# Attention with FFN on eight cores: maxima of four units spread through memory, first queries in float32, the end's quantising steps by halves

### Which function is being tuned?

```python
def ref(x, w_q, b_q, w_k, b_k, w_v, b_v, w_o, b_o, w_ffn):   # x: 2048 x 256, 16 heads of 128
    h = layernorm(x)
    q, k, v = (heads(h @ w + b) for w, b in ((w_q, b_q), (w_k, b_k), (w_v, b_v)))
    logits = q @ k.T / sqrt(128), causal mask
    x = x + softmax(logits) @ v @ w_o + b_o
    h = layernorm(x)
    # fp8 e4m3 quantise and dequantise per block of 128, of rows and of weights
    return x + dequantised(h) @ dequantised(w_ffn).T
```

### What does the change do?

- The maxima of units 1 to 4 (in their order) go to all partitions by a store of `row_max` to a row in device memory and a broadcast load into the buffer `max_moved`, instead of TensorE's four transposes into `max_rows`. The turned maxima of these units are taken with another stride, so that the store is in the order of the columns. The buffer `sum_row` is gone, its copies go to `largest`.
- The first pair of heads' queries are made by four float32 matmuls from unsplit rows (`own_whole`, one more ScalarE copy) and unsplit weights, instead of 12 fp32r matmuls from split ones. Tile 0 isn't split any more.
- At the end, each quantising step from the block maximum on is done for the 128 columns of each half separately, each with its own semaphore, and the transposes wait for their own half.
- All orders are rewritten (ScalarE's is cut here; one of the warm-up groups of 8 transposes moves ahead of the own rows' transposes).

```diff
--- before.py
+++ after.py
@@ -76,6 +76,17 @@
 MOVED = UNITS - 2
+
+MAX_MOVED = (1, 2, 3, 4)
+N_MAX_MOVED = len(MAX_MOVED)
+MAX_SPREAD = [(v,) for v in range(UNITS) if v not in MAX_MOVED]
+
+
+def spread_before(v):
+
+    return sum(u < v for u, in MAX_SPREAD)
+
+
 TURNED = [(v,) for v in range(MOVED, UNITS)]
@@ -97,7 +108,7 @@
 WHOLE = (0,1,3,5,7)
-SPLIT = [(n,) for n, (kind, k) in enumerate(TILES) if kind == "q" or k not in WHOLE]
+SPLIT = [(n,) for n, (kind, k) in enumerate(TILES) if n > 0 and (kind == "q" or k not in WHOLE)]
 LATE = [("v", k) for k in range(PAIRS)] + [("o", k) for k in range(PAIRS)]
@@ -116,12 +127,13 @@
 FP8_STEPS = 8
-ROW_STEPS = 9
+ROW_STEPS = 10
+WHOLE_STEPS = 3
 ROOT_STEPS = 5
...
 PE_KINDS = {"i": [(k,) for k in range(len(WARM_MORE))], "o": [()], "q": ALL_PAIRS, "u": KEYED, "x": ALL_GROUPS, "S": ALL_FILLS, "t": ALL_UNITS,
-            "m": ALL_UNITS, "V": ALL_FILLS, "r": TURNED, "b": TURNED, "a": ALL_PAIRS, "p": PROJECTED, "w": [()], "z": ROW_TILES, "f": ROW_TILES}
-ACT_KINDS = {"d": [(k,) for k in range(NORMS)], "G": HI_ON_ACT, "X": LATE_HI_ON_ACT, "h": NORM_ON_ACT, "o": [()], "q": SPLIT_PAIRS, "u": KEYED,
+            "m": MAX_SPREAD, "V": ALL_FILLS, "r": TURNED, "b": TURNED, "a": ALL_PAIRS, "p": PROJECTED, "w": [()], "z": ROW_TILES, "f": ROW_TILES}
+ACT_KINDS = {"d": [(k,) for k in range(NORMS)], "G": HI_ON_ACT, "X": LATE_HI_ON_ACT, "h": NORM_ON_ACT, "O": [()], "o": [()], "q": SPLIT_PAIRS, "u": KEYED,
              "x": ALL_GROUPS, "C": ALL_FILLS, "E": ALL_FILLS, "H": ALL_FILLS, "s": TURNED, "c": EXTRACTED, "b": TURNED,
@@ -131,18 +143,18 @@
-PE_ORDER = ("ioiiqquuquuquuquuquuxquuquuxuuxxSSSSSSSSSStSmxSSxSSxSSxSVStSVmSSSVVSVVVVtSSSSVmVSSVSVVSSVSSVSVVVtSSS"
-            "VmSVVVVVtSSSVSVVSSSSmSVVVVVVSSSSVSStVVSmVSVVVSSSVSSVVVVSSSSSVSSVSVtVmVVVVVSSVVtVVVVVVVVVmVVVVVVrVbwa"
-            "rabaaaaaappppppppppppppppzifzf")
...
-DVE_ORDER = ("nloqquunquuqluuquuqnuulquuqxuuxuYuxxMMnMMnMMMMltMMBMBxMBMxMMBBxMLMBMLBMtBeLBMLBBLBeMLBBLMBMMLLLBcMtc"
-             "LBBMMMLBLMeLLBMeMLBrBMMMMLLBLMctMLcBLLMMBBBLMLeBBcLBMtcLMBrLBMLLBBMLMBMBMBBLLxLMBMLMMMLBMMeLLtMccrBL"
-             "LMeBBLLMBMcBcBMLMMBLLLeLBBBBeMMBLMBrMLMBLMLMMMLtrLLBBBLBLBBLLBccMMLBBLBLLBLBrLBLLtBBBLLLLBLBLLcrcccr"
-             "aaAaAaAaAaAaAwaAAyZZZZRZZZZRRRZRyZZZZZZRZRZRZRRff")
-POOL_ORDER = ("WWWWWWWWWWWhbvhXhvhvXvXvXvvvXXXXXXXXXXXX")
+PE_ORDER = ("iioiqquuquuquuquuquuxquuxquuuuxxSSSSSSSSSStSmxSSxSSxSSxSVStSVSSSVSVSVtVVVSSSSVSSVVVVVVSSSSSVVtVSSSVS"
+            "VVVVVtSSVSSVVSVVSSVVSSSSVSVSVSVtVSmVVSVVSSVSSSVSSVVVSSSSSSVSVVtVmVVVVVSSVVVVtVVVVVVmVVVVVVVrVbwaraba"
+            "aaappapapppppppppppppzifzf")
...
+DVE_ORDER = ("nloqquuqnuuquulquuqnuulquuqxuuxuYuxxMMnMMnMMMMltMMMxMMBBxMBBMxMLBMMLtBMLMLMBBLMMMeLBBBLLMLtcMLBMcBML"
+             "BBBBBMMLLMLLeLBBBLLMMBMLMBMLLrxtBccMLLMMMBBLBBBLLcBcMBeBBBMBLLLMLtMrLBMMLMMLLLMBMBeMBMLBMMLLtccBBBeM"
+             "LLBBeMLccBLMLMBBLMrMMeMeMLBLBLLBLMMBLMMrBMMBMLLtLBBBBBLLBBBLrcBcMLLMLLBBBBBLBLtBLLLrLLLLBLBLeLcrcccr"
+             "aaAAaaAaAaAaAAawAyZZZZRZZZZZRRRRZyZZZZRZRZZRZRZZRff")
+POOL_ORDER = ("WWWWWWWWWWbhvhhvhXvvXXvvXvvXXXXXXXXXXXX")
...
@@ -187,7 +199,7 @@
         row_max = sb("row_max", [P, BLOCKS])
-        sum_row = sb("sum_row", [P, COLS])
+        max_moved = sb("max_moved", [P, COLS])
         totals = sb("totals", [P, 2, UNITS, BLOCKS])
@@ -228,6 +240,7 @@
         own_t_hi, own_t_lo = (own_t[:, i, :, :] for i in range(2))
+        own_whole = largest[:, :].rearrange("p (c n) -> p c n", c=DC)
...
@@ -498,6 +515,16 @@
                 sp.dma_start(raw[:, n % RAWS, :], (w_v if kind == "v" else w_o)[k]).then_inc(raw_loaded[n % RAWS], 16)
+
+            def move_max(v):
+
+                i = MAX_MOVED.index(v)
+                sp.wait_ge(top_read, v + 1)
+                sp.dma_start(max_rows_out[i, :].rearrange("(p b) -> p b", p=P), row_max[:, :]).then_inc(max_out, 16)
+                sp.wait_ge(max_out, 16 * (i + 1))
+                if i > 0:
+                    sp.wait_ge(sub_done, fill_no(v, 0))
+                sp.dma_start(max_moved[:, :], max_rows_out[i:i + 1, :].broadcast_to([P, COLS])).then_inc(max_in, 16)
@@ -537,10 +564,19 @@
             sp.dma_start(wf_rows[:, :, :], w_ffn).then_inc(ffn_loaded, 16)
-            for n in range(LATE_SLOTS + 1):
+            for n in range(LATE_SLOTS):
                 load_late(n)
-            for v in range(2):
-                move_totals(v)
+            move_max(1)
+            load_late(LATE_SLOTS)
+            move_max(2)
+            put_totals(0)
+            take_totals(0)
+            put_inverse(0)
+            move_max(3)
+            put_totals(1)
+            take_totals(1)
+            move_max(4)
+            put_inverse(1)
             for n in range(LATE_SLOTS + 1, LATE_SLOTS + RAWS):
@@ -581,7 +617,7 @@
                 src, both = staged[:, n % STAGED, :], tile_parts(TILES[n])
-                if n == 0:
+                if n == SPLIT[0][0]:
                     pool.wait_ge(h_done, 1)
@@ -694,10 +730,20 @@
+                bank = bank_for("q", k)
+                if k == 0:
+                    pe.wait_ge(staged_loaded[0], 16)
+                    pe.wait_ge(own_whole_done, 1)
+                    w = staged[:, 0, :].rearrange("p (c n) -> p c n", c=DC)
+                    for e in range(2):
+                        for c in range(DC):
+                            mm = pe.matmul(bank[:, e * OWN:(e + 1) * OWN], w[:, c, e * P:(e + 1) * P], own_whole[:, c, :],
+                                           start=c == 0, stop=c == DC - 1)
+                    mm.then_inc(front_filled, 1)
+                    return
                 split(pe, TILE_NO["q", k])
-                if k == 0:
+                if k == 1:
                     pe.wait_ge(front_read, FRONT_NO["o",] + 1)
-                bank = bank_for("q", k)
                 w = tile_parts(("q", k)).rearrange("p s (c n) -> p s c n", c=DC)
@@ -751,7 +797,8 @@
                 for b in range(BLOCKS):
-                    mm = pe.transpose(shared[:, 0, b * P:(b + 1) * P], largest[:, b * P:(b + 1) * P], ident[:, :])
+                    cols = largest[:, :].rearrange("p (n b) -> p b n", b=BLOCKS)[:, b, :] if v in MAX_MOVED else largest[:, b * P:(b + 1) * P]
+                    mm = pe.transpose(shared[:, 0, b * P:(b + 1) * P], cols, ident[:, :])
                 mm.then_inc(top_filled, 1)
@@ -801,7 +848,7 @@
                 for b in range(BLOCKS):
-                    mm = pe.transpose(max_rows[:, b * P:(b + 1) * P], sum_row[:, b * P:(b + 1) * P], ident[:, :])
+                    mm = pe.transpose(max_rows[:, b * P:(b + 1) * P], largest[:, b * P:(b + 1) * P], ident[:, :])
                 mm.then_inc(sums_filled, 1)
@@ -859,9 +906,9 @@
                     pe.wait_ge(spread_read, UNITS - MOVED)
-                pe.wait_ge(row_step[r], ROW_STEPS)
                 need(pe, quant_t_done, DC * r)
                 for b in range(DC):
+                    pe.wait_ge(block_step[r][b], ROW_STEPS - WHOLE_STEPS)
                     pe.transpose(quant_bank(b), yq_rows[:, r, b * P:(b + 1) * P], ident[:, :]).then_inc(quant_filled, 1)
@@ -930,6 +977,10 @@
+            def own_at_once():
+                filled("o")
+                act.activation(own_whole.rearrange("p c n -> p (c n)"), front_bank("o"), ACT.Copy, scale=2 * SCALE).then_inc(own_whole_done, 1)
+
             def own():
@@ -987,8 +1038,9 @@
                 act.wait_ge(pv_done, made(v, DC - 1))
+                act.wait_ge(top_filled, UNITS)
                 need(act, sums_filled, v - MOVED)
-                act.activation(sum_row[:, :], product_bank(v, DC - 1), ACT.Copy).then_inc(sum_copied, 1)
+                act.activation(largest[:, :], product_bank(v, DC - 1), ACT.Copy).then_inc(sum_copied, 1)
...
@@ -1168,16 +1220,20 @@
                 dve.wait_ge(top_filled, v + 1)
-                need(dve, shift_done, v)
+                if v - 1 in MAX_MOVED:
+                    dve.wait_ge(max_out, 16 * (MAX_MOVED.index(v - 1) + 1))
+                need(dve, shift_done, spread_before(v))
                 dve.tensor_reduce(row_max[:, :], shared[:, 0, :].rearrange("p (b k) -> p b k", b=BLOCKS), AX.X, ALU.max)\
...
             def subtract_max(v, f):
-                if f == 0:
-                    dve.wait_ge(shift_done, v + 1)
+                if f == 0 and v in MAX_MOVED:
+                    dve.wait_ge(max_in, 16 * (MAX_MOVED.index(v) + 1))
+                elif f == 0:
+                    dve.wait_ge(shift_done, spread_before(v) + 1)
                 dve.wait_ge(copied, fill_no(v, f) + 1)
                 cols = fill_cols(logit_cols(v, f), v, f)
-                dve.tensor_tensor(cols, cols, unit_cols(max_rows[:, :], v, f), ALU.subtract).then_inc(sub_done, 1)
+                dve.tensor_tensor(cols, cols, unit_cols((max_moved if v in MAX_MOVED else max_rows)[:, :], v, f), ALU.subtract).then_inc(sub_done, 1)
@@ -1263,33 +1319,38 @@
-                need(dve, row_step[r], k)
                 stats, moments, *_ = last_norms
```

(76 more changed lines are left out.)

### What did one profiled run look like?

How to read it: one execution, slowest core, us unless ns; L and a number is a source line. 1 busy time by engine, 2 the same in 40 slices (tenths; PEclk the granted TensorE clock), 3 DMA queues, 4 the chain that set the end, 5 groups by cost and what they waited for, 6 DMA issues and landing times.

```text
span 272.7 us, 5246 instructions; the slowest of 8 cores (270.7 to 272.7 us)
## 1 busy us (share of the span) xinstructions
PE 263.2 (97%) x1430; PEld 224.9 (82%) x1430; DVE 214.4 (79%) x436; ACT 169.6 (62%) x329; POOL 74.1 (27%) x84
## 2 busy tenths in 40 slices
PE   7899999999999999999999999999999999999992
PEld 7899987888887888888888888878888788899981
DVE  2388989789997883797988388899879997549674
ACT  3359954897649764636756445947639988755300
POOL 1765648396660000000022200000000553643100
PEclk9999999999999999999999999999999999999996
DMA  5959723022200000000032100000000227900001
GB/s 133 292 148 236 220 53 64 1 27 74 71 8 0 1 0 4 0 2 2 9 50 62 59 1 1 3 0 0 4 0 2 77 54 145 247 24 0 2 0 40
DMA packets 10036, 14.43 MB, mean 53 GB/s; under 512 B 3596, under 2 KB 5004, under 8 KB 9880
## 3 DMA queue, kind: packets, MB, share of 16 engines
q1 hardware_dynamic: 10008, 14.11, 20.5%
HBM read 13.80 MB, written 0.30 MB: 52 GB/s over the span
## 4 chain that ended last, share of the span: by engine, by line
PE 84%; DVE 8%; issue 4%; DMA 1%; ACT 1%; DVEq 0%; ACTq 0%
PE score L663 36%; PE product L663 32%; PE shared L663 8%; PE score L723 3%; DVE logits L1180 2%; PE shared L754 1%; DVE parts L1186 1%; DMA y<-x_own 1%; PE max_rows L763 1%; DVE largest L1166 1%; PE product L692 1%; PE product L885 1%; DVE score L1158 1%; PE shared L692 1%; DVE uc_lo L1056 1%
## 5 line engine op out<-in xcount | busy, mean ns | idle before, releaser
L663 PE MATMUL product<-parts,h_parts 128*128 128x512 f32 (+1 forms) x420 | 96.9, 381 | 0.5 <-DVE parts L1186 0.4
L663 PE MATMUL score<-uc_hi,ht_parts 128*128 128x512 f32 (+1 forms) x304 | 95.5, 379 | 0.1
L663 PEld LDWEIGHTS product<-parts,h_parts 128*128 128x128 f32 x420 | 75.9, 188 | 15.8 <-issue 1.2
L973 ACT ACTIVATE logits<-score 128x512 f32<-128x512 f32 x72 | 40.9, 571 | 43.9 <-DVE largest L1166 28.7
L663 PEld LDWEIGHTS score<-uc_hi,ht_parts 128*128 128x128 f32 x304 | 56.1, 188 | 12.3 <-issue 2.6
L663 PE MATMUL score<-uc_lo,ht_parts 128*128 128x512 f32 (+1 forms) x152 | 56.7, 373 | 0.0
L1166 DVE TENSOR_TENSOR largest<-score,largest 128x512 f32<-128x512 f32 (+1 forms) x64 | 41.9, 655 | 16.3 <-PE score L663 13.2
L1186 DVE TENSOR_TENSOR parts<-logits,parts 128x512 fp32r<-128x512 f32 x72 | 48.7, 693 | 6.0 <-ACT parts L985 5.8
L978 ACT ACTIVATE logits<-logits 128x512 f32<-128x512 f32 x72 | 42.4, 603 | 10.4 <-DVE logits L1180 10.3
L985 ACT ACTIVATE parts<-logits 128x512 fp32r<-128x512 f32 x72 | 42.1, 602 | 6.7 <-PE product L663 5.6
L1180 DVE TENSOR_TENSOR logits<-logits,max_rows 128x512 f32<-128x512 f32 x72 | 45.2, 649 | 1.1 <-PE max_rows L763 1.1
(11 more groups left out here) (167 smaller groups left out, 311.4 us busy)
## 6 DMA issues: line engine op xcount, KB each, us to landing
logits<-w_q SPq DMA_DIRECT2D x8, 256.0 KB, 4.9
logits<-w_k SPq DMA_DIRECT2D x8, 256.0 KB, 5.2
logits<-x SPq DMA_DIRECT2D x4, 512.0 KB, 7.3
raw<-w_v SPq DMA_DIRECT2D x8, 256.0 KB, 4.1
raw<-w_o SPq DMA_DIRECT2D x8, 256.0 KB, 4.4
logits<-inverse_rows SPq DMA_DIRECT2D x1, 1536.0 KB, 12.5
base<-w_v_last SPq DMA_DIRECT2D x8, 128.0 KB, 3.8
y<-x_own SPq DMA_DIRECT2D x1, 256.0 KB, 3.3
```

Of the source, the lines that this page charges most:

```text
L663: mm = pe.matmul(dst, lhs[a], rhs[b], start=start and i == 0, stop=stop and i == 2)
L973: act.activation(logit_cols(v, f)[:, 0:w], score_bank(v, f)[:, 0:w], ACT.Copy).then_inc(copied, 1)
```

### What were the times without the change?

| | |
|---|---|
| time, median of 3 (lowest, highest) | 273.65 us (273.43, 273.95) |
| profiled execution: its own time | 274.19 us |
| its span, slowest core (all cores) | 272.7 us (270.7 to 272.7) |
| granted TensorE clock, cores | 0.991 to 0.997 |
| busy: PE, PEld, DVE, ACT, POOL | 97%, 82%, 79%, 62%, 27% |
| chain that ended last | PE 84%, DVE 8%, issue 4% |
| DMA | 14.43 MB, 53 GB/s on average |

### What happened to the run time?

The kernel now needs 0.67% more time.

The change makes the kernel slower: 275.61 us, median of 4 runs (the fastest 275.04), against 273.54 us before; the ratio is 1.0067, 95% interval 1.0045 to 1.0089. Predicted were 271.0 us and a range of 269.7 to 272.9. The profiled execution took 275.64 us, its span on the slowest core is 274.0 us (cores 271.9 to 274.0), the granted clock 0.994 to 0.999. PE is busy for 263.3 us of it, as before (263.2), though its four-transpose groups are gone for four units.

What follows compares the result with a forecast made beforehand. TensorE, busy for 97% of the span, was taken to set the time. Savings of 1.76 us (transposes), 1.1 (first queries) and 0.2 (end) summed to 3.1 us, less 0.5 discounted, giving 271.0 us, range 269.7 to 272.9.

Steps and rivals of the forecast that it cites:

- Work taken off TensorE shortens the span nearly one for one: Through the middle: four units lose their four transposes, 4 x 0.44 = 1.76 us, if what TensorE consumes comes in time.
- 14 VectorE steps, about 9 us, to cover a road of 7.5 us: Second unit's maxima through memory: steps at 0.65 us each in between should mostly cover some 7.5 us to first subtraction.
- the 3.8 at least: Maxima's road through memory: a broadcast like the base row's costs at least 3.8 us, beside a store of 3.3 us.
- The way to lose that the prediction named, starved products: Four round trips starve exponentials, then products, by over a microsecond each: about 275 us; slower in all had chance 0.11.
- The first queries take 0.87 us as four float32 matmuls instead of 1.56, and end near 10.4 us: At the start: four float32 matmuls replace 12 matmuls, with half the 1.75 us filler behind own rows; end 10.4, not 11.95.
- the 1.1 us of gain kept for the front: At the start: 1.1 of the 1.55 us kept, since second queries wait for split own rows after a whole copy.
- At the end the halves bring 0.2 us: Last quantising steps: halves hide VectorE gaps but add fixed instruction costs; 0.2 us off the 1.8 us wait.
- VectorE may not follow a faster TensorE: Around 62 to 83 us the chain already runs over VectorE; 0.5 us is discounted from the 3.1 us sum.

### Why was the prediction wrong?

**The main cause.** The change also swaps two steps of GpSimd, the residual addition and the first split of rows. The prediction counted TensorE's work, the way of the maxima through memory and the quantising steps at the end; what this swap does to VectorE it put at nothing, without a reason, and that is its step that failed first. With only that swap in the kernel before, the ratio is 1.0065 (1.0045 to 1.0085), the same as of the whole change, 1.0067. The row split, 2.36 us of GpSimd reading two tiles in on-chip memory, then lies over VectorE's mask instruction of 16 columns. The mask is held until the split ends, 0.23 to 2.35 us by core instead of 0.22; the last low part of the keyed queries stands behind it on VectorE, and TensorE waits for that (1.5 us on the slowest core) with nothing else to do. With the swap taken back in the changed kernel the mask takes 0.23 us, the first fill ends 1.05 us earlier, and its single timed run is 274.48 us where the kernel before took 274.20 on that chip. The rest of the change nearly cancels: its middle alone (maxima through memory, orders from the first scores to the projections) costs 0.43% and its end alone (quantising by halves) brings 0.33%. What is left of the front, the float32 queries and the new order of the first steps, has no ratio of its own: the front alone, swap included, took 277.3 us in its single timed run, where the nine timed runs with the swap alone took 274.78 to 276.65 us. The prediction says nothing of GpSimd, which was busy for 27% and stood in one wait of TensorE only, the first; but the swap stood in the diff, and the page before had the row split's 2.4 us.

This is what the Trainium skill says under "SBUF — State Buffer", Who interferes with whom: VectorE and GpSimd share one pair of ports, an instruction takes it whole, "the other fully blocks", and a VectorE instruction with at most one input in on-chip memory, outside its two-port modes, is free of it. The section names `tensor_scalar`, the mask's operation, among those that can run in a two-port mode; in which mode the mask ran no trace shows. The traces agree with the block: the mask, with its input and output in on-chip memory, started 0.04 us behind the split on the slowest core and ended 0.04 us behind it, while subtractions that read one operand from the accumulator banks took 0.68 us beside the same split. The page's remark that issue order decides who blocks agrees as far as it was seen: wherever the split held the mask, the split had started first, and it took its 2.36 us; where the mask started 0.19 us ahead of it, the mask took 0.23 us.

**Work taken off TensorE shortens the span nearly one for one.** This failed for what took the place of the work. Four units' transposes, 4 x 0.44 = 1.76 us, did go. But with the middle of the change alone, its maxima going by the road through memory, TensorE stalled for 1.64 us more between 50 and 165 us than with the same orders and the maxima by TensorE. The time with the road was 1.0043 of before (1.0027 to 1.0059) and without it 1.0022 (1.0010 to 1.0033). The prediction had counted 14 VectorE steps, about 9 us, to cover a road of 7.5 us for the second unit only. For the fourth unit, in the changed kernel, the store took 2.71 us and the broadcast 5.80, 8.9 us from the end of the reduction to the first subtraction, and VectorE stood for 1.37 us:

```profile
115.11 0.68 DVE L1226 TENSOR_REDUCE row_max<-shared 128x4 f32<-128x512 f32 x1
...
124.69 1.30 DVE L1236 TENSOR_TENSOR logits<-logits,max_moved 128x512 f32<-128x512 f32 x2 [1.37 <-DMA max_moved<-max_rows_out]
```

A broadcast of one row to 128 partitions took 6.1 us in the median, not the 3.8 at least that a smaller one had shown. The way to lose that the prediction named, starved products, is this; it put it at over a microsecond a unit and gave it the whole loss, and it was 1.64 us in all. That its figure for this case, about 275 us, lies near the measured 275.61 is luck, since the main cause is another.

**The first queries take 0.87 us as four float32 matmuls instead of 1.56, and end near 10.4 us.** The term was mis-sized: they took 1.93 us and ended at 11.78, where the old ones ended at 11.95. The rows named 0.87 us for four records, and a float32 matmul leaves two records (the four new ones leave eight), so these were two matmuls, 0.43 us each; the four come to 1.73 and more. Three fp32r matmuls of the same 256 columns take 0.36 us, so the float32 one is the dearer by 20%. What it could save is the wait for the splits. But eight of the filler transposes now stood ahead of the own rows' transposes, which started at 8.33 us instead of 7.82 (mean of cores), and the first scores started at 37.35 instead of 37.10. Kernels with the front of before, GpSimd's swap or not, have 7.82 to 8.08 and 37.10 to 37.32 at these marks, so a loss of 0.25 us is not shown; what is shown is that the 1.1 us of gain kept for the front did not come, even before the mask.

**At the end the halves bring 0.2 us.** The way was right and the size too small: the end alone gave 0.9967 (0.9955 to 0.9979), 0.9 us. The wait for the last quantised rows fell from 1.8 to 1.4 us, the one before the last matmul from 0.4 to 0.3; in the profile of that kernel the stretch behind the last projection is 0.53 us shorter (10.14 against 10.67, mean of cores). The other 0.4 us of the 0.9 is not found in that profile.

**VectorE may not follow a faster TensorE.** This discount of 0.5 us had the right direction. The rewritten orders with the maxima by TensorE still cost 0.22%, and they are nearly level with before up to the sixth unit's maximum (162.31 against 162.04 us, mean of cores) and lose 0.6 us between it and the last projection; TensorE has two new stalls of 0.7 us there, at 220 us (products) and 256 us (projections). In the changed kernel two of VectorE's low parts took 1.83 us together instead of 1.28 next to GpSimd's tile splits there:

```profile
216.14 1.83 DVE L1242 TENSOR_TENSOR parts<-logits,parts 128x512 fp32r<-128x512 f32 x2
...
216.41 3.57 POOL L615 TENSOR_TENSOR ht_parts<-raw,ht_parts 128x256 fp32r<-128x256 f32 x4 [50.95 <-ACT ht_parts L974]
```

That this is the same exclusion as the mask's was not tried by itself, but a count over the eight cores of the changed kernel bears it out. The low parts have both inputs in on-chip memory: 62 of the 576 took over 0.8 us, and all 62 lay beside a GpSimd instruction. Subtractions from `max_rows` have one input in the accumulator banks: 129 of the 320 lay beside a GpSimd instruction, and none took over 0.69 us. In the kernel before it was 51 low parts, so the cost is not new; what the new orders add to it was not separated. A subtraction from `max_moved` has both inputs in on-chip memory, so the road also brings new instructions into that exclusion: 13 of the 256 took over 0.8 us, up to 1.23, all beside GpSimd. Their share of the 1.64 us was not separated from the late landings.

### What carries over to other kernels?

In a kernel with a written order on each engine, look in the diff for every swap, on the idle engines too, and ask which long GpSimd instruction will then lie over which VectorE instruction with all its operands in on-chip memory, above all where the chain changes hands and TensorE has nothing else to do. Before a transfer replaces work on the bounding engine, take its time from start to first use for every unit, with the landing of a broadcast of its own size, and compare it with the steps that each unit has in between, not with those of one. When the profile gives a price by records, find out how many records one instruction leaves.

### What did the runs show that was not expected?

- One swap of two GpSimd steps, with the same work, made an eight-core kernel of 274 us slower by 0.65%, through a mask instruction of 16 columns that took up to 2.35 us instead of 0.22.
- The wait varies between cores of one execution from nothing to its full length (0.23 to 2.35 us), by offsets of a few tenths of a microsecond; the time goes by the worst core, 274.9 us where the best had 271.1.
- Of VectorE's 576 low parts, with both inputs in on-chip memory, 62 took over 0.8 us (up to 1.27, where one of 512 columns takes 0.68 as a rule), every one beside a GpSimd instruction; of the 129 subtractions beside GpSimd with one input in the accumulator banks none took over 0.69 us.
- A float32 matmul of 256 columns took 0.43 us as two records of 0.216; three fp32r matmuls took 0.36.
- A store of 2 KB over 128 partitions took 2.7 us to land and the broadcast of that row to all partitions, 256 KB, 6.1 us (3.8 to 7.0), where loads of 256 KB of weights took 4.0 to 5.5 in the median.
